# Splitting q and k on GpSimd from an fp32 copy, instead of on VectorE from PSUM

**Profile.** How to read it: one execution, slowest core, us unless ns; L and a number is a source line. 1 busy time by engine, 2 the same in 40 slices (tenths; PEclk the granted TensorE clock), 3 DMA queues, 4 the chain that set the end, 5 groups by cost and what they waited for, 6 DMA issues and landing times.

```text
span 182.8 us, 2801 instructions
## 1 busy us (share of the span) xinstructions
PE 174.1 (95%) x1044; PEld 102.4 (56%) x1044; DVE 122.0 (67%) x258; ACT 105.8 (58%) x176; POOL 53.5 (29%) x43
## 2 busy tenths in 40 slices
PE   7989999999999999999999999999999999999970
PEld 7558677787777774444446444543644544444740
DVE  0761418447273746869986995997899597694564
ACT  5772425475472709587586767858676665871220
POOL 1357054225050020200720360081055009008160
PEclk9999999999999999999999999999999999999996
DMA  6995286600024000600260071032015000000111
GB/s 190 364 402 220 61 237 186 209 0 0 4 57 117 0 0 4 146 28 0 57 176 0 3 182 48 0 84 88 0 38 140 0 5 25 33 0 0 61 53 63
DMA packets 7758, 14.99 MB, mean 82 GB/s; under 512 B 1089, under 2 KB 1473, under 8 KB 7745
## 3 DMA queue, kind: packets, MB, share of 16 engines
q1 hardware_dynamic: 7744, 14.82, 27.0%
HBM read 8.52 MB, written 2.10 MB: 58 GB/s over the span
## 4 chain that ended last, share of the span: by engine, by line
PE 66%; DVE 23%; ACT 3%; DMA 3%; issue 2%; SPq 1%; ACTq 0%; DVEq 0%
PE acc L357 18%; PE scores L297 18%; DVE neg_max L532 11%; PE acc L327 8%; PE acc L316 8%; PE acc L330 8%; DVE qk_low L522 3%; DMA x_nodes<-xn 3%; ACT probs L459 3%; DVE stats L555 2%; PE scores L268 2%; PE acc L367 2%; PE acc L383 2%; DVE moments L559 1%; DVE y L551 1%
## 5 line engine op out<-in xcount | busy, mean ns | idle before, releaser
L459 ACT ACTIVATE probs<-scores,neg_max 128x1024 f32<-128x1024 f32 x64 | 71.3, 1115 | 39.2 <-DVE neg_max L532 39.2
L532 DVE TENSOR_REDUCE neg_max<-scores 128x1 f32<-128x1024 f32 x64 | 75.2, 1219 | 18.9 <-PE scores L297 18.9
L357 PE MATMUL acc<-probs,ax_scaled 128*64 128x512 f32 x224 | 51.9, 598 | 0.0
L297 PE MATMUL scores<-qk_high 64*128 64x512 f32 x64 | 30.3, 473 | 0.8 <-ACT probs L459 0.8
L297 PE MATMUL scores<-qk_high,k_high 64*128 64x512 f32 x64 | 30.3, 473 | 0.0
L357 PEld LDWEIGHTS acc<-probs,ax_scaled 128*64 128x64 f32 x224 | 14.7, 136 | 25.8 <-issue 25.5
L650 POOL TENSOR_TENSOR cent<-y,moments 128x512 f32<-128x512 f32 x7 | 7.3, 1048 | 67.2 <-DVE moments L559 67.2
L330 PE MATMUL acc<-xn_low,adj_high 128*128 128x512 f32 x64 | 25.6, 399 | 1.1 <-DVE xn_low L517 1.1
L327 PE MATMUL acc<-xn_high,adj_high 128*128 128x512 f32 x64 | 26.2, 410 | 0.0
L297 PE MATMUL scores<-qk_high,qk_low 64*128 64x512 f32 x64 | 25.0, 391 | 0.0
L297 PE MATMUL scores<-qk_high,k_low 64*128 64x512 f32 x64 | 25.0, 391 | 0.0
(11 more groups left out here) (52 smaller groups left out, 211.3 us busy)
## 6 DMA issues: line engine op xcount, KB each, us to landing
adj_raw<-adjT SPq DMA_DIRECT2D x6, 512.0 KB, 5.7
x_nodes<-xn SPq DMA_DIRECT2D x8, 256.0 KB, 5.0
x_half<-xT SPq DMA_DIRECT2D x8, 256.0 KB, 2.9
k_high<-qk_high SPq DMA_DIRECT2D x16, 128.0 KB, 2.3
k_low<-qk_low SPq DMA_DIRECT2D x16, 128.0 KB, 2.3
out<-normed SPq DMA_DIRECT2D x7, 256.0 KB, 2.5
adj_raw<-adj_early SPq DMA_DIRECT2D x4, 256.0 KB, 5.4
out<-y SPq DMA_DIRECT2D x2, 128.0 KB, 1.7
```

The costliest lines, as they stand in the source:

```text
L297: last = nc.tensor.matmul(buffer_of(j)[:, h, :], keys(own, other, par, h, j), queries[rows(h), par, h, :], start=(n == 0), stop=(n == len( ...
L357: last = nc.tensor.matmul(acc[rows(h), b % 2, :], ax_scaled[:, b % 2, j, :], probs[:, b % 2, j, h * BANK:(h + 1) * BANK], start=(j == 0), ...
L459: nc.scalar.activation(probs[:, par, j, :], buffer_of(j)[:, :, :].rearrange("p h m -> p (h m)"), ACT.Exp, bias=neg_max[:, par, j:j + 1], a ...
L532: nc.vector.tensor_reduce(neg_max[:, batch % 2, j:j + 1], buffer_of(j)[:, :, :].rearrange("p h m -> p (h m)"), AX_X, ALU.max, negate=True) ...
```

**Old kernel.**

| | before |
|---|---|
| time, median of 3 (lowest to highest) | 185.07 us (184.33 to 185.09) |
| profiled execution: time / span | 184.88 / 182.8 us |
| TensorE matmul busy | 174.1 us, 95% |
| VectorE busy | 122.0 us, 67% |
| ScalarE busy | 105.8 us, 58% |
| GpSimd busy | 53.5 us, 29% |
| chain that ended last, by engine | PE 66%, DVE 23%, ACT 3%, DMA 3% |
| granted TensorE clock | 0.992 |

**Reference program.**

```python
Q = einsum('bnc,oc->bno', x, Wq) + bq
K = einsum('bnc,oc->bno', x, Wk) + bk
V = einsum('bnc,oc->bno', x, Wv)
score = softmax(einsum('bnc,bmc->bnm', Q, K), axis=1)
score = einsum('bnm,mc->bnc', score, adj)
out = layernorm(x + einsum('bnm,bmc->bnc', score, V))
```

**Modification.** ScalarE adds the bias and copies q and k to a new SBUF tile `qk_full` in fp32. GpSimd rounds that to `qk_high` (two passes of 128x512 a batch) and subtracts to `qk_low` (two more). VectorE's subtractions are gone. TensorE's wait before chunk 2 (and before the second projection) is for ScalarE's copy instead of the subtraction. `qk_full` has one buffer, so ScalarE's next copy waits for GpSimd's subtraction. The first projection is placed ahead of the second adj group. In GpSimd's queue the split stands behind adj groups 2, 4 and 7 for batches 0, 1 and 2, and behind the division of each loop turn for batches 3 to 7.

```diff
+        qk_full = sb("qk_full", [P, HALVES, BANK])
...
                 if batch == 1:
-                    pe.wait_ge(qk_split, HALVES)
+                    pe.wait_ge(qk_copied, HALVES)
...
                 if j == 2 and batch + 1 < B:
-                    pe.wait_ge(qk_split, (batch + 1) * HALVES + HALVES)
+                    pe.wait_ge(qk_copied, (batch + 1) * HALVES + HALVES)
...
             adj_times_x(0)
-            adj_times_x(1)
             pe.wait_ge(w_landed, 16)
             project(0)
+            adj_times_x(1)
             adj_times_x(2)
...
-            def round_qk(batch, h):
+            def copy_qk(batch, h):
                 act.wait_ge(projected, batch + 1)
-                if batch > 1:
-                    act.wait_ge(scores_ready, (batch - 1) * NCH)
-                nc.scalar.activation(qk_high[:, batch % 2, h, :], scores[0][:, h, :], ACT.Identity,
-                                     bias=bias[:, h:h + 1]).then_inc(qk_rounded, 1)
+                if batch > 0:
+                    act.wait_ge(qk_split, batch * HALVES)
+                nc.scalar.activation(qk_full[:, h, :], scores[0][:, h, :], ACT.Identity,
+                                     bias=bias[:, h:h + 1]).then_inc(qk_copied, 1)
...
-            def split_qk(batch, h):
-                dve.wait_ge(qk_rounded, batch * HALVES + (h + 1))
-                nc.vector.scalar_tensor_tensor(
-                    out=qk_low[:, batch % 2, h, :], in0=scores[0][:, h, :], scalar=bias[:, h:h + 1],
-                    in1=bits(qk_high[:, batch % 2, h, :]), op0=ALU.add, op1=ALU.subtract).then_inc(qk_split, 1)
...
+            def split_qk(batch):
+                par = batch % 2
+                for h in range(HALVES):
+                    pool.wait_ge(qk_copied, batch * HALVES + h + 1)
+                    if batch > 1 and h == 0:
+                        pool.wait_ge(scores_ready, (batch - 1) * NCH)
+                    nc.gpsimd.tensor_copy(qk_high[:, par, h, :], qk_full[:, h, :]).then_inc(qk_rounded, 1)
+                for h in range(HALVES):
+                    pool.wait_ge(qk_rounded, batch * HALVES + h + 1)
+                    nc.gpsimd.tensor_tensor(qk_low[:, par, h, :], qk_full[:, h, :], bits(qk_high[:, par, h, :]),
+                                            ALU.subtract).then_inc(qk_split, 1)
...
-            for group in range(EARLY_ADJ, NCH):
-                split_adj(group)
+            for j in range(EARLY_ADJ, NCH):
+                split_adj(j)
+                if j == 2:
+                    split_qk(0)
+                if j == 4:
+                    split_qk(1)
+                if j == 7:
+                    split_qk(2)
             pool.wait_ge(ax_copied, NCH)
             divide_ax(0)
...
                     normalize(b - 1)
                 if b + 1 < LAST:
                     divide_ax(b + 1)
+                if b + HEAD + 1 < B:
+                    split_qk(b + HEAD + 1)
```

More of the change, by code:

```diff
@@ L127, in gnn_resnorm_kernel @@
         adj_rounded = sem("adj_rounded")
-        qk_rounded = sem("qk_rounded")
+        qk_copied = sem("qk_copied")
         exp_done = sem("exp_done")
@@ L132, in gnn_resnorm_kernel @@
         xn_split = sem("xn_split")
-        qk_split = sem("qk_split")
         max_done = sem("max_done")
@@ L140, in gnn_resnorm_kernel @@
         var_done = sem("var_done")
+        qk_rounded = sem("qk_rounded")
+        qk_split = sem("qk_split")
         constant_set = sem("constant_set")
@@ L465, in exps @@
                     for h in range(HALVES):
-                        round_qk(batch + 1, h)
+                        copy_qk(batch + 1, h)
                 for j in SCORE_BURSTS[i]:
@@ L480, in _ @@
             for h in range(HALVES):
-                round_qk(0, h)
+                copy_qk(0, h)
             round_adj(3)
@@ L538, in maxima @@
                     maximum(batch, j)
-                    if j == 0 and batch + 1 < B:
-                        for h in range(HALVES):
-                            split_qk(batch + 1, h)
             def reciprocals(batch):
@@ L569, in _ @@
             copy_ax(1)
-            for h in range(HALVES):
-                split_qk(0, h)
             copy_ax(2)
```

**After the run.** New time over old: 0.9884, so faster.

| | before | after |
|---|---|---|
| time, median of 4 (lowest to highest) | 184.97 us (184.33 to 185.09) | 182.72 us (182.56 to 182.76) |
| ratio, 95% interval | | 0.9884 (0.9860 to 0.9907) |
| span of the profiled execution | 182.8 us | 180.7 us |
| busy: TensorE / VectorE / ScalarE / GpSimd | 174.1 / 122.0 / 105.8 / 53.5 us | 173.2 / 111.2 / 105.2 / 81.9 us |
| chain that ended last: PE / DVE | 66% / 23% | 90% / 3% |

A forecast was written before the change was run, and what follows sets the result against it. Without VectorE's 1.32 us of subtractions, TensorE was to bound each turn at about 15.3 us instead of 15.66: about 0.36 us over four turns, 1.4 us. Sum: 185.07 - 1.4 = 183.7 us, range 182.5 to 185.6 us.

The forecast's parts named there:

- The turn limited by TensorE: Loop turn once VectorE's subtractions go: TensorE rules at about 15.3 us instead of 15.66, returning about 0.36 us a turn.
- an estimated 0.25 us: In a TensorE-limited turn: time the scores after the projection save by following it directly, taken off 14.49 plus 1.06 us.
- The burst sequence before the first turn: Stretch before the repeating turns from about 78 us: no gain counted; the forecast gain came from four turns only.
- 1.4 us: Whole kernel: forecast gain over four loop turns, about 0.36 us each, taken from 185.07 us.
- GpSimd's longer way: Loop turns: four GpSimd passes, 4.8 us a batch; k_low lands near 100.3, needed near 102, so nothing is paid.
- The way to a slower kernel: Five batches: k_low about 1 us late, TensorE stalls, about 188.7 us; chance of slower by over 0.5% 0.16.
- reorders without shortening: TensorE's first 70 us: first projection ahead of the second adj group reorders an unbroken run of work without shortening it.
- The release of the PSUM tile by a copy: Each batch: ScalarE still does its two passes, now into fp32; nothing counted for GpSimd's longer way.

**Why the prediction was right in direction and mechanism, and too small.**

**The main cause.** Before, two VectorE subtractions (1.32 us) stood between the maximum of chunk 0 and that of chunk 1. They lay on a path that made each batch's turn of the loop 15.66 us long: VectorE's queue, ScalarE's exp of chunk 1, then TensorE's chunk 4, which reuses chunk 1's buffer. With them gone TensorE alone sets the turn, 15.18 us, and four turns give 1.93 of the 2.11 us by which a late aggregation burst of TensorE (155.31 us before, 153.20 after) moved forward. Two subtractions of no use put in the same place, everything else as changed, brought the turn back to 15.55 us and the time to 184.19 us (the kernel before took 184.71 us beside it; these two subtractions are 0.12 us shorter than the removed ones). The same two one maximum later left it at 15.18 us and 182.53 us, although VectorE was then busy for longer (13.78 us a turn instead of 13.07).

**The turn limited by TensorE: forecast 15.3 us, measured 15.18.** This is the step that failed, by its size. The prediction took the last turn (14.49 us, no projection), added the projection's 1.06 and took off an estimated 0.25 us that the following scores save. They save 0.34 us: two chunks take 1.38 us behind a projection and 1.72 without one. The prediction gives no row for its 0.25 us. The first burst of the loop in the trace of before gives just that (1.48 us behind a projection, against 1.73 us in the last turn), but the bursts at 27.12 and 51.19 us of the same trace already had 1.40. With the rows of after, 14.45 + 1.06 - 0.34 = 15.17 us. So a turn gave 0.48 us and not 0.36; over four turns that is 0.5 us.

**The burst sequence before the first turn: forecast nothing, measured 0.22 us.** The prediction counted four turns only, where the chain passed through VectorE. The stretch from the first projection of the loop to the burst at 78 us was TensorE's in both chains, yet shrank from 7.77 to 7.55 us. In the chain the five chunks' scores there took 1.48 + 2.51 us and then 1.46 + 2.29. Before, the exp of chunk 1 ran from 75.96 to 77.16 us and the matmuls of chunk 4 began at 77.21; after, that exp was over by 75.94. With the useless subtractions back between the maxima the second burst took 2.41 us, 0.12 more than after, and these are 0.12 us shorter than the real pair. So this too is the same cause, in a wait too short to bring VectorE into the chain.

**The rest of the sum.** The last turn gave 0.04 us and the head cost 0.08. That makes 2.11 us of span; the times differ by 2.25 us, where 1.4 us was forecast.

**GpSimd's longer way costs nothing: held, with more room than forecast.** The prediction priced four passes at 4.8 us and k_low's landing 2 us ahead of need. They took 3.65 us, since the two rounding passes took 1.17 us together and only the subtractions (2.52 us) came near the price, and k_low landed 3.1 us ahead. The way to a slower kernel, k_low late in every batch, did not happen. The Trainium skill, page "GPSIMD Engine Reference", section "4.1 Engine selection", says that work with one input runs at about line rate on GpSimd and work with two inputs about half as fast as on VectorE; this trace agrees, with 0.57 us from start to start for a one-input pass of 512 on GpSimd and 1.28 us for a two-input one, against 0.68 us for a two-input one on VectorE.

**The new order at the start "reorders without shortening": held against the kernel before, but it is not idle.** The loop's first projection began at 70.48 us after and 70.40 before. With the old order restored in the changed kernel, TensorE waited 0.70 us for k_low until 27.6 us, the span was 0.6 us longer and the time 183.60 us instead of 182.72. The order hides the first split, which the prediction did not look at: it weighed GpSimd's longer way in the loop's turns only.

**The release of the PSUM tile by a copy** is what the prediction took for granted when it counted nothing for GpSimd's longer way, and that held. With TensorE's wait ahead of chunk 2 put back to the finished split, the kernel took 214.27 us in one execution, and its span grew by 31.5 us: five waits of 24.1 us in all, and 7.7 us more for the scores and bursts behind the four stops of about 5 us, where the granted clock was 0.50 to 0.61 in the scores and about 0.85 in two of the bursts.

**What to carry to other kernels.**

When an engine's queue is on the chain of waits, price an operation by its place. Here the same 1.2 us of VectorE's work cost 0.37 us a turn ahead of the maximum that the next exp waits for, and nothing behind it. The gain from taking it away ends where the next engine's own turn begins, so read that floor from a stretch where this engine alone makes the chain, and take its small terms (what an operation saves by following another) from the stretches that repeat, not from one. A slower engine may take work over if the shared buffer is released by a copy and the longer way ends before its result is needed; look at the first batch too, where no turn lies ahead to hide it.

**What the runs showed of the hardware.**

A VectorE subtraction of 128x512 with both inputs in SBUF took 0.68 us in all ten of its executions in the kernel that had two of them put between the maxima of chunks 0 and 1. In the kernel with the pair behind the maximum of chunk 1 the pair took 2.13 us in the turns at 90, 105, 120 and 135 us, where it ran beside GpSimd's `normed`, which itself took 1.15 us instead of 1.04. Its first pair, at 74.3 us with no GpSimd operation beside it, took 1.28 us. The timelines of that kernel show the pair, its second subtraction alone, and `normed`:

```profile
104.83 2.13 DVE L537 TENSOR_TENSOR xn_low<-x_nodes,xn_high 128x512 fp32r<-128x512 f32 x2
```

```profile
105.43 1.53 DVE L537 TENSOR_TENSOR xn_low<-x_nodes,xn_high 128x512 fp32r<-128x512 f32 x1
```

```profile
105.27 1.15 POOL L669 TENSOR_TENSOR normed<-cent,rstd 128x512 f32<-128x512 f32 x1
```

The second of the pair took 1.53 us, 0.85 more than 0.68, of the 0.99 us that it ran beside GpSimd's operation (105.43 to 106.42). Between the maxima the pair of the turns ran beside GpSimd's `rstd` (8 elements a partition) and was not stretched. The Trainium skill, page "GPSIMD Engine Reference", section "8. Key points", states that GpSimd shares its SBUF interfaces with VectorE and contends with VectorE instructions that have two SBUF inputs; this overlap agrees. The subtractions that the change removed read one input from PSUM, and they were not stretched. In the kernel before, that of 53.07 us (0.74 us) ran beside a GpSimd subtraction of 128x1024 from 51.36 to 53.77 us that took its usual 2.41 us, and all sixteen took 0.742 to 0.751 us (smallest, median and largest in ns in the row):

```profile
L522 DVE SCALAR_TENSOR_TENSOR qk_low<-scores,weights,qk_high x16: 742/744/751, 21.2 to 136.6; 128x512 fp32r<-128x512 f32 x16
```

In the kernel whose TensorE waits for GpSimd's finished split, TensorE's granted clock was 0.50, the 1.2 GHz level, over the 4.3 us of scores from 99.40 us, behind a stop of 5 us. It was 0.50 and 0.61 in the scores behind other such stops and 1.00 behind one of 3.7 us; a turn without stops has 1.00. The Trainium skill, page "TensorE: Matmul & The Clock Gate", section "What's actually happening", gives 1.2 GHz as the clock of the idle state; the stretch from 99.40 us, 0.50 of 2.4 GHz, agrees.
